# One group of products per tile instead of two: pair copies of 128 elements, interleaved sample tiles and another order of TensorE's steps

## The diff under test

GROUP goes from 64 to 128: one step of products per tile, 64 matmuls on each half of the rows, fills all four banks, and each copy of pairs takes one sample position (of four) and up to 4 columns from 32 products, 128 elements per partition; an engine has 20 such copies per tile, as it had per half tile. There is no second buffer: a tile's products wait for the copies of the tile before. ORDER is new. In the last tile the matmuls of layer 1 on the bottom vectors come after all pair copies. The padding of `embT` and `pairs`, nine copies of ScalarE between its steps before, becomes two memsets of VectorE ahead of its steps. A tile holds every fourth sample instead of 128 consecutive ones: the loads of ids and bottom are contiguous for each partition, the one-hot copies read PSUM with a stride of four elements, and y is written with that stride.

```diff
-GROUP = 64
+GROUP = 128
 PRODUCTS = GROUP // PACK
 GROUPS = P // GROUP

 ORDER = """
-    q10 q11 g00 q12 q13 q14 g01
-    g10 q20 a00 a01 q21 a02 a03 q22 g11 q23 b0
-    q24 a10 g20 c0 a11 a12 a13 q30 q31 g21 b1
-    q32 a20 a21 q33 a22 q34 a23 g30 c1 g31 b2
+    q10 q11 q12 g00 q13 q14 g10 a00 a01 a02 a03 q20 q21 b0 a10 a11 q22 a12 a13 c0 b1
+    q23 q24 g20 q30 c1 q31 q32 a20 a21 a22 a23 q33 b2 q34 g30
 """

-            sp.dma_start(idx[:], ids.rearrange("(t p) f -> p t f", p=P)).then_inc(s_idx, 16)
+            sp.dma_start(idx[:], ids.rearrange("(p t) f -> p t f", t=TILES)).then_inc(s_idx, 16)
...
-                    sp.dma_start(bot[:], bottom.rearrange("(t p) d -> p t d", p=P)).then_inc(s_bottom, 16)
+                    sp.dma_start(bot[:], bottom.rearrange("(p t) d -> p t d", t=TILES)).then_inc(s_bottom, 16)

                 if g == 0:
-                    pe.wait_ge(s_pad, SLOT - NF + PAIR_CHUNKS)
-                if g >= 2:
-                    pe.wait_ge(s_pairD, moved(DVE_SAMPLES, g - 1))
-                    pe.wait_ge(s_pairA, moved(ACT_SAMPLES, g - 1))
+                    pe.wait_ge(s_pad, 1)
+                if g:
+                    pe.wait_ge(s_pairD, moved(DVE_SAMPLES, g))
+                    pe.wait_ge(s_pairA, moved(ACT_SAMPLES, g))
...
-                            gram_ps[left * SLOT:left * SLOT + PAIR_ROWS, g % 2 * BANKS + m // IN_BANK, at:at + PAIR * NF],
+                            gram_ps[left * SLOT:left * SLOT + PAIR_ROWS, m // IN_BANK, at:at + PAIR * NF],

                 if step == "last_layer1":
-                    pe.wait_ge(s_pairD, moved(DVE_SAMPLES, GROUPS * TILES - 1))
-                    pe.wait_ge(s_pairA, moved(ACT_SAMPLES, GROUPS * TILES - 1))
+                    pe.wait_ge(s_pairD, moved(DVE_SAMPLES, GROUPS * TILES))
+                    pe.wait_ge(s_pairA, moved(ACT_SAMPLES, GROUPS * TILES))
                     for n in range(N1):
                         layer1_bottom(last1[n], t, n)
-                    pe.wait_ge(s_pairD, moved(DVE_SAMPLES, GROUPS * TILES))
-                    pe.wait_ge(s_pairA, moved(ACT_SAMPLES, GROUPS * TILES))
                     for n in range(N1):
                         layer1_pairs(last1[n], t, n).then_inc(s_last1mm, 1)

             elif step == "onehot":
-                src, dst = work_ps[:, BANK[n], :, :].rearrange("p t b -> p (t b)"), embT[:, :, 1 + i]
+                src = work_ps[:, BANK[n], :, :].rearrange("p a b -> p (a b)").rearrange("p (b t) -> p t b", t=TILES)
+                dst = embT[:, :, 1 + i].rearrange("p (t b) -> p t b", t=TILES)

-                    src = pair_ps[s * SLOT:s * SLOT + rows, first:first + BANKS, :, at:at + cols]
+                    src = pair_ps[s * SLOT:s * SLOT + rows, :, :, at:at + cols]

             one_hot(0, 2, CHUNKS // 2)
+            nc.vector.memset(embT[:, :, NF:SLOT], 0.0).then_inc(s_pad, 1)
+            nc.vector.memset(pairs[:], 0.0).then_inc(s_clear, 1)

-            padding = [embT[:, :, slot] for slot in range(NF, SLOT)] + [pairs[:, c, :] for c in range(PAIR_CHUNKS)]
...
-                    if n < len(padding):
-                        nc.scalar.copy(padding[n], zeros[:]).then_inc(s_pad, 1)
```

More of the change, by code:

```diff
@@ L220, in build @@
         s_pad = sem("s_pad")
+        s_clear = sem("s_clear")
         s_less = sem("s_less")
@@ L482, in move_pairs @@
             b0 = t * P + h * GROUP
-            first = (GROUPS * t + h) % 2 * BANKS
             before = moved(samples, GROUPS * t + h)
@@ L530, in _ @@
                 if step == "gram":
+                    if t == 0:
+                        dve.wait_ge(s_clear, 1)
                     dve.wait_ge(s_gram, GROUPS * t + i + 1)
@@ L543, in _ @@
                     dve.wait_ge(s_ymm, TILES)
-                    nc.vector.tensor_copy(y[:, t * P:(t + 1) * P], last3).then_inc(s_y, 1)
+                    nc.vector.tensor_copy(y[:, t:B:TILES], last3).then_inc(s_y, 1)
         @block.scalar
@@ L583, in _ @@
                         move_turned(nc.scalar.copy, n, step, t, i, s_turnA)
-                    if n < len(padding):
-                        nc.scalar.copy(padding[n], zeros[:]).then_inc(s_pad, 1)
                 if step == "gram":
+                    if t == 0:
+                        act.wait_ge(s_clear, 1)
                     act.wait_ge(s_gram, GROUPS * t + i + 1)
@@ L600, in _ @@
                     act.wait_ge(s_ymm, t + 1)
-                    nc.scalar.copy(y[:, t * P:(t + 1) * P], h2_ps[0:1, N2, :]).then_inc(s_y, 1)
+                    nc.scalar.copy(y[:, t:B:TILES], h2_ps[0:1, N2, :]).then_inc(s_y, 1)
                 if step == "last_layer1":
```

## The computation

```
e = stack([tbl_f[ids[:, f]] for f in range(26)], axis=1)   # 512 x 26 x 128, tables of 1000 to 125000 rows
all_emb = concatenate([bottom[:, None, :], e], axis=1)      # 512 x 27 x 128
gram = einsum('bfd,bgd->bfg', all_emb, all_emb)
z = gram[:, triu_i, triu_j]                                 # 351 products of a sample
h = relu(concatenate([z, bottom], axis=1) @ W_top1 + b_top1)   # 479 -> 512
h = relu(h @ W_top2 + b_top2)                                  # 512 -> 256
y = h @ W_top3                                                 # 256 -> 1
```

## The kernel as it stood

| | before |
|---|---|
| median of three runs | 140.01 us |
| profiled execution: its time | 138.61 us |
| profiled execution: its span | 136.8 us |
| PE busy | 102.3 us (75%) |
| ACT busy | 91.7 us (67%) |
| DVE busy | 80.3 us (59%) |
| POOL busy | 73.7 us (54%) |
| mean granted TensorE clock | 0.875 |
| chain that ended last, by engine | PE 44%, ACT 19%, DMA 16%, DVE 15%, issue 4% |
| 27.2 to 49.3 us | ACT 21.93 of 22.10 us busy |
| 54.87 to 128.2 us (first products to last pair copy) | PE 52.80, ACT 55.77, DVE 46.73 of 73.33 us busy |

### Profiler output for the unedited kernel

The page is one execution under the profiler, slowest core; times in us unless marked ns, Lnnn a source line. Parts: engine busy times, 40 slices in busy tenths (PEclk is TensorE's granted clock), DMA queues, the critical chain, the costliest instruction groups (busy, mean ns, idle before and its releaser), DMA issues.

```text
span 136.8 us, 2595 instructions
## 1 busy us (share of the span) xinstructions
PE 102.3 (75%) x969; PEld 86.9 (64%) x969; DVE 80.3 (59%) x211; ACT 91.7 (67%) x236; POOL 73.7 (54%) x79
## 2 busy tenths in 40 slices
PE   6808994959299999713935999099990999719994
PEld 2206673846278877612935999099980999619892
DVE  0057475772878991382288846838978201888511
ACT  4042317399999992999299978938999233899621
POOL 2068787877788777877787778777750000000000
PEclk9985699999869999975797799999997579975799
DMA  2998847576677328921121122112110000000000
GB/s 55 204 216 203 205 158 204 156 204 191 170 164 205 97 65 328 306 56 42 58 62 55 41 58 62 52 44 62 58 50 12 5 0 0 5 0 0 0 0 1
DMA packets 6894, 13.18 MB, mean 96 GB/s; under 512 B 2449, under 2 KB 3473, under 8 KB 6754
## 3 DMA queue, kind: packets, MB, share of 16 engines
q1 hardware_dynamic: 4448, 8.05, 22.1%
q0 software_dynamic: 2304, 4.72, 12.6%
q10 hardware_dynamic: 130, 0.26, 0.5%
HBM read 13.02 MB, written 0.00 MB: 95 GB/s over the span
## 4 chain that ended last, share of the span: by engine, by line
PE 44%; ACT 19%; DMA 16%; DVE 15%; issue 4%; SPq 1%; ACTq 0%
DMA raw<-in_tbl 16%; DVE pairs L493 12%; ACT pairs L493 12%; PE h_ps L385 10%; PE work_ps L374 9%; PE work_ps L352 6%; PE work_ps L354 6%; PE h_ps L381 5%; ACT embT L478 3%; PE work_ps L340 3%; PE work_ps L385 3%; DVE lo L511 2%; ACT embT L585 1%; PE work_ps L457 1%; ACT hi L565 1%
## 5 line engine op out<-in xcount | busy, mean ns | idle before, releaser
L302 POOL DMA_INDIRECT emb<-in_tbl,idx x72 | 72.9, 1013 | 27.5 <-issue 21.6
L493 DVE COPY pairs<-work_ps 27x64 f32<-27x64 f32 (+7 forms) x160 | 41.9, 262 | 23.1 <-PE work_ps L374 18.3
L493 ACT COPY pairs<-work_ps 27x64 f32<-27x64 f32 (+7 forms) x160 | 42.1, 263 | 10.0 <-PE work_ps L374 6.2
L352 PE MATMUL work_ps<-pick,hi 125*128 125x512 f32 x64 | 28.2, 440 | 10.5 <-DVE lo L511 9.1
L506 DVE TENSOR_SCALAR pick<-idb,rowid 125x1024 fp32r<-125x1024 int32 x32 | 22.7, 752 | 11.7 <-ACT idb L558 11.7
L478 ACT COPY embT<-work_ps 128x512 f32<-128x512 f32 (+1 forms) x24 | 24.2, 1048 | 7.5 <-PE work_ps L340 4.8
L354 PE MATMUL work_ps<-pick,lo 125*128 125x512 f32 x64 | 27.1, 423 | 0.0
L352 PEld LDWEIGHTS work_ps<-pick,hi 125*128 125x128 f32 x64 | 13.5, 210 | 15.2 <-issue 4.9
L374 PE MATMUL work_ps<-embT 128*59 128x54 f32 x512 | 16.6, 228 | 0.3 <-ACT embT L478 0.3
L374 PEld LDWEIGHTS work_ps<-embT 128*59 128x59 f32 x512 | 15.7, 143 | 1.6 <-issue 0.5
L340 PE MATMUL work_ps<-ident,emb 128*128 128x128 f32 x72 | 11.7, 287 | 5.6 <-ACT embT L478 4.2
(11 more groups left out here) (35 smaller groups left out, 51.2 us busy)
## 6 DMA issues: line engine op xcount, KB each, us to landing
raw<-in_tbl SPq DMA_DIRECT2D x8, 448.0 KB
idb<-in_ids_onehot SPq DMA_DIRECT2D x7, 250.0 KB
emb<-in_tbl,idx POOLq DMA_INDIRECT x72, 3.6
w1p<-in_w_pairs SPq DMA_DIRECT2D x1, 1024.0 KB
w2s<-in_w SPq DMA_DIRECT2D x1, 512.0 KB, 6.4
raw<-in_tbl SPq DMA_DIRECT2D x8, 52.0 KB
bot<-in_bottom SPq DMA_DIRECT2D x1, 256.0 KB, 12.7
w1b<-in_w_bottom SPq DMA_DIRECT2D x1, 256.0 KB
```

The lines of the kernel that those rows point to most:

```text
L302: pool.indirect_dma_start(emb[:, t % 2, slot - FIRST_GATHERED, :], None, tables[f], bass.IndirectOffsetOnAxis(ap=idx[:, t, f:f + 1], axis= ...
L352: nc.tensor.matmul(acc, hi[:, k % SPLITS, chunk, :], pick[:, c, half, :], start=(c + half == 0), stop=False)
L493: copy(dst.rearrange("p g (k m) -> p k m g", k=BANKS), src).then_inc(done, 1)
```

## Timing with the edit

Slower: a run takes 4.3% more time than it did.

The changed kernel takes 146.09 us (median of four, 144.92 to 149.11) against 139.66 us (median of four, 139.11 to 140.19): ratio 1.0433, 95% interval 1.0341 to 1.0524. It is slower by 4.3%.

The account below looks back on a forecast made before the run. From about 55 us, turns of PE and the pair copiers take the time. Shorter front, cheaper copies, exposed products and 2 us of slow clock end copies at 127.5 us; with the tail, span about 137.3, time 139.8 us, range 136.3 to 143.2.

Parts of the forecast that it names:

- Copies of 128 elements in some 0.40 us, 8 us a tile: Pair copies: 0.38 to 0.40 us each, 8 us a tile instead of 11.5, 14 us less per engine over four tiles.
- The product step no longer overlaps copies: With one buffer, a product step of 3.8 us at full clock, up to 4.9 at a mixed one, stands outside copies.
- The replay of the turns: Products, copies and layers step by step: first products at 52.5 us, copies ending at 127.5 instead of 128.2.
- The front: Before the first products: 3.5 us off without ScalarE's padding copies, less 1.5 us for q12 and its copy standing ahead.
- TensorE's clock: Turns replayed at PE's full clock; waits of 8 us should leave it slow at times, for about 2 us.
- The tail: After the last copies: 8.6 us before, plus 1 to 1.9 us for the bottom matmuls.
- The bottom matmuls after the last copies: Last tile's layer 1: bottom matmuls, 1.94 us, now come after the last copies, adding 1 to 1.9 us.

## Review

### Why the prediction was wrong

The prediction was 139.8 us, with a range of 136.3 to 143.2, and nearly even chances for faster and slower. The changed kernel took 146.09 us, 4.3% slower than before.

**The main cause: the new order of TensorE's steps.** The changed kernel with the old order took 138.27 us, with no difference from before that could be resolved (ratio 0.9985, 0.9824 to 1.0146). The kernel before with the new order, its two buffers and small copies kept, took 154.38 us (ratio 1.121, 1.1121 to 1.1299). The order alone costs some 8 us in the new kernel and 15 to 17 in the old one. Its largest piece is the steps ahead of the third tile's products: layer 2 of the first tile, layer 1 and layer 2 of the second, 83.2 to 95.7 us in the trace, while VectorE waited 13.31 us for the next transposes and no tile's products were ready to copy. With the third tile's last transposes and products alone moved ahead of the second tile's layer 1, the changed kernel took 140.8 us, 5.3 less, with a ratio to the kernel before of about 1.019 instead of 1.0433, and its third products began at 86.1 instead of 97.4 us; 1.9 of these 11.3 us were there before the moved steps.

**Copies of 128 elements in some 0.40 us, 8 us a tile: right.** They took 0.373 us (VectorE) and 0.374 us (ScalarE) busy, and 8.05 us for a tile's twenty, 14.5 us less for VectorE over the four tiles where 14 were forecast. The step from 64 to 128 elements cost 1.8 ns for each element more (for the form of 27 rows 0.267 to 0.380 us on ScalarE and 0.265 to 0.377 on VectorE). By the Trainium skill (VectorE: DVE Perf Modes, the section on the TRN2 errata) VectorE would copy one element a cycle of 0.96 GHz out of PSUM, an estimated 1.04 ns; the measurement decides. The Trainium skill also has a reason to offer: SBUF — State Buffer, in the section "Door 1: The DMA port swizzle", tells of a penalty for each access that crosses to a new 16-byte line, and these copies write with a step of 16 bytes. The traces agree in kind, not as a proof: before the change a padding copy of 512 elements took 0.68 us into contiguous `pairs` and 1.14 us into `embT`, which is written with a step of 128 bytes. The pair copies also read PSUM with a step, of 54 elements, and no run separates the two sides; where the change made the one-hot copies read with a step of four elements, the copies of 512 elements took 1.09 us on ScalarE on average, and 1.11 before.

**The product step no longer overlaps copies, so most of the copies' gain is taken back: right in kind.** With the old order VectorE was busy 34.5 us in the stage of the turns instead of 46.7 before, and idle 35.0 instead of 26.6: of 12.2 us, 8.4 came back as waiting. Nearly all of the 3.8 that were left, and of the 2.0 by which the first products began earlier, went into the tail, which grew from 8.6 to 14.1 us. There the last layer 2 in the string had waited 7.97 us for a copy of y behind the last pair copies and now stood behind them itself (3.4 us), as did the bottom matmuls of the last layer 1 (1.75 us).

**The replay of the turns: this is the step that failed.** The forecast went through the steps one by one, from first products at 52.5 us to the end of the span at 137.3. It had the right sequence, and every mark in it came later than forecast:

| | forecast | measured |
|---|---|---|
| first products begin | 52.5 us | 55.1 us |
| second tile copied | 78 us | 82.0 us |
| third products begin | 92 us | 97.4 us |
| fourth products begin | 113.5 us | 121.6 us |
| last copy ends | 127.5 us | 133.4 us |
| end of the span | 137.3 us | 144.7 us |

The forecast of 127.5 us for the last copy has 2 us for TensorE's clock in it, the four above it have none.

- The front, 2.6 us. It was to give 3.5 us for ScalarE's padding, less 1.5 for the transposes of one more quad ahead of the first products. The second term was right: this quad costs 1.44 us (2.73 against 1.29 us from the start of the transposes ahead of it to the first products). The first was mis-sized: those transposes started 1.2 us earlier than before. Rid of its padding, ScalarE waited for each of the last four tables, 0.5 to 1.5 us, and its casts of them started 4.2 to 5.0 us apart, so the arrival of the tables set the pace. One trace does not size this term: in those of two other kernels with the same steps up to there the gain was 1.7 and 2.6 us, and in that of the old order with layer 3 of the second tile moved ahead of the last products it was 3.5.
- TensorE's clock, 1.9 us. It got one lump of 2 us, and three stretches cost 3.9: the second tile's products took 5.49 us at a granted clock of 0.64 instead of 3.7 (5.0 to 6.4 in the other kernels that make a tile's products in one step), the layer 2 at 83.2 us 3.36 instead of 2.0, and the first block of layer 1 after 110 us 1.84 instead of 1.07. Of the two low stretches that the forecast named in the kernel before, one was misplaced: the granted clock was 0.50 from 106.25 to 110.6 us and from 122.5 to 126.1 us, but 0.98 at 128.3.
- The transposes of the fourth tile, 2.0 us where nothing was put down. Four of them needed a bank that VectorE emptied only after its pair copies, and layer 1 stood behind them in TensorE's queue: it began at 111.2 us, 2.0 us after the copies had ended.
- The tail, 1.5 us: 11.3 instead of the 9.8 in the sum. To the 8.6 of before came 1.9 for the bottom matmuls and 0.7 for the pair matmuls behind them, 4.4 us to the next matmul instead of 3.7, at a granted clock of 0.80 instead of 0.98.

These four make 8.0 us; the rest of the steps were 0.6 us quicker than replayed, which leaves the 7.4 by which the span was missed. The order's worth was seen in words ("stands between the second and third tiles' products") but not judged against the string it replaced, where, behind the first tile's layer 1, only one layer 2 and one of four blocks of the second tile's layer 1 stood ahead of the third products.

**The bottom matmuls after the last copies, priced at 1 to 1.9 us: wrong as a separate term.** They took 1.9 us in the trace, to the start of the next matmul, but with them ahead of the wait the kernel took 145.83 us against 146.09, which shows no gain, and the tail was 10.8 us instead of 11.3. They had been running at a granted clock of 0.50; without them the first pair matmuls ran low in their place, and the 32 took 5.8 us instead of 4.4.

What stays open: how much of the change's parts other than the order is worth in time. Together, with the old order, they are inside the noise of 1.5%; with one more step moved (layer 3 of the second tile ahead of the last products) the kernel took 137.58 us beside 140.14, with ranges that overlap and a ratio of about 0.996. With the two memsets alone, and nothing else changed, the kernel before took 138.2 us beside 139.26 (ratio 0.9996, 0.9847 to 1.0145). The strided tiles and loads were not run alone.

### What to carry to other kernels

The order of the steps in the queue that feeds the others decided more here than cheaper copies or a second buffer: put the next products as early as their inputs allow and let the layers run under the copies. Look in each engine's in-order queue for a small copy (here y, and one transposed quad) that stands behind a long one while another engine waits for it. Replay the old order with the same care as the new before pricing a new one.

### What the runs showed of the hardware

Work taken away from TensorE after a long idling gave back little: 1.9 us of matmuls removed made the tail 0.5 us shorter. It had idled 6 to 8 us in each case that follows. From their start to the start of the next matmul, the same 32 pair matmuls of the last tile took 3.6 us (granted clock 1.00) behind 5.1 us of other matmuls, 4.4 us behind 1.9 us of them in the changed kernel, and 5.8 us behind none (0.61). In the two kernels with a step moved ahead (the third products, and layer 3), where 1.9 us stood ahead too, they took 5.1 us (0.69) and 5.6 us (0.62): how soon the clock rose differs with the same work ahead. The Trainium skill (TensorE: Matmul & The Clock Gate, "What's actually happening") puts it as throttled by default and released by activity; the traces agree: the granted clock was 0.50 in the 1.9 us of matmuls right behind 8.1 us of idling, and 1.00 behind 5.1 us of them.
